# A longer schedule for the first tile's normalization, and four buffers for raw weight chunks in place of two

### What is the reference?

```python
# per batch element: x is 2048 x 1024
h = layernorm(x) * (1 + ca) + sa
q, k, v = rope(h @ Wq), rope(h @ Wk), h @ Wv       # 16 head pairs of 2 x 32, v of 64
for pair in range(16):
    w = softmax(q0 @ k0.T / sqrt(32)) - lam * softmax(q1 @ k1.T / sqrt(32))
    attn = w @ v
    attn = attn * rsqrt(mean(attn * attn) + 1e-5) * g * (1 - LAMBDA_INIT)
x = x + ga * (attn @ Wo)
h = layernorm(x) * (1 + cb) + sb
# ternary weights (scale: mean of |w|), activations rounded to 8 bits by row
x = x + gb * bitlinear(silu(bitlinear(h, w_gate)) * bitlinear(h, w_up), w_down)
```

### What does the change do?

Each duo gets a record (`Way`) of the steps at which its hops stand. For the second to fourth tiles it holds the same steps as before. For duos 0 to 6 `normalize` stands 12 steps after the duo's end in place of 9, the MS piece 20 in place of 12, and `attend` 33 in place of 20. For duo 7 they are 12, 18 and 26, so the O pieces of the first tile start at step 156 in place of 150. Two duos are then open at once, so odd duos of the first tile keep their result in `rtmp[0]` in place of `ua`. The raw weight chunks get four buffers, and each is asked for four chunks ahead of its use in place of two. WS and the last 16 chunks stand eight steps later.

```diff
@@ -121,6 +122,13 @@
 duo_end = lambda dd: 16 * dd + 16
 
 
+
+
+Way = namedtuple("Way", "sums rec rows use ms store load root spread result")
+WAY = [Way(3, 6, 8, 12, 20, 2, 4, 7, 9, 13)] * 7 + [Way(3, 6, 8, 12, 18, 1, 2, 4, 5, 8)]
+WAY += [Way(2, 4, 6, 9, 12, 1, 2, 4, 5, 8)] * (NQT * NDUO - 8)
+
+
 def _schedule():
 
 
@@ -141,15 +149,17 @@
         kind, f = key[0], key[1]
         after = lambda k, n: done[k] + n if k in done else None
         if kind == "MS":
-            return duo_end(f) + 12
+            return duo_end(f) + WAY[f].ms
         if kind == "WS":
-            return 113
+            return 121
         if kind == "O":
+            last = WAY[8 * f + 7]
+            first = 128 * (f + 1) + last.ms + last.result + 2
             if key[2] or not f:
-                return 128 * (f + 1) + 22 + key[2]
+                return first + key[2]
 
             rounded = after(("SC", f - 1), 13)
-            return rounded and max(128 * (f + 1) + 22, rounded)
+            return rounded and max(first, rounded)
         if kind == "M":
             return after(("O", f, 7), 2)
         if kind == "T":
@@ -338,8 +348,8 @@
     wds = [at(sa, f"wds{i}", [128, 4096], FP8) for i in range(2)]
 
     sw_ = ExitStack()
-    at(sw_, "wpad", [128, 20 * QT], F32)
-    wfp = [at(sw_, f"wfp{i}", [128, 2048], F32) for i in range(2)]
+    at(sw_, "wpad", [128, 12 * QT], F32)
+    wfp = [at(sw_, f"wfp{i}", [128, 2048], F32) for i in range(4)]
     wgt = at(sw_, "wgt", [128, 2048], BF16)
     wqn = [at(sw_, f"wqn{i}", [128, 2048], FP8) for i in range(2)]
     sw_.close()
@@ -354,6 +364,9 @@
     diag, hmx, s1b, scb = gs, th, meanS, rstd
 
     run = meanS
+
+
+    u_of = lambda dd: rtmp[0] if dd < 8 and dd % 2 else ua
 
     def pq(ic):
 
@@ -400,9 +413,9 @@
         return ("sum", n) if n < 48 else ("tern", n - 16)
 
 
-    quiet = [s for s in range(4, 150) if s % 8 != 7]
-
-    late = [s for s in quiet if s >= 115]
+    quiet = [s for s in range(4, 165) if s % 8 != 7]
+
+    late = [s for s in quiet if s >= 123]
 
     def wstep(n):
         return quiet[2 * n] if n < 48 else late[15 * (n - 48) // 8]
@@ -480,34 +493,34 @@
                 y.dma_start(bass.AP(dr["zscr"], 4096 * (n // 2 % 2) + 512 * (n % 2), [[1024, 4], [1, 512]]),
                             bass.AP(zs[n % 2], 0, [[32 * QT, 4], [1, QT]])).then_inc(sm(f"z_stored{n % 2}"), 16)
             for dd in range(max(0, s // 16 - 4), min(32, s // 16)):
-                i, e, ms = dd % 2, duo_end(dd), done[("MS", dd)]
-                if s == e + 2:
+                i, e, ms, way = dd % 2, duo_end(dd), done[("MS", dd)], WAY[dd]
+                if s == e + way.sums:
                     y.wait_ge(sm("z_stored0"), 16 * (dd + 1))
                     y.wait_ge(sm("z_stored1"), 16 * (dd + 1))
                     y.dma_start(zt[i][:].rearrange("p (r c) -> p r c", r=4),
                                 bass.AP(dr["zscr"], 4096 * i, [[8, 128], [1024, 4], [1, 8]])).then_inc(sm(f"zt_in{i}"), 16)
-                elif s == e + 4:
+                elif s == e + way.rec:
                     y.wait_ge(sm("rec_set"), dd + 1)
                     y.dma_start(bass.AP(dr["rscr"], 4096 * i, [[8, 128], [1024, 2], [1, 8]]),
                                 rec[:].rearrange("p (r c) -> p r c", r=2)).then_inc(sm("rec_stored"), 16)
-                elif s == e + 6:
+                elif s == e + way.rows:
                     y.wait_ge(sm("rec_stored"), 16 * (dd + 1))
                     if dd:
                         y.wait_ge(sm("ratio_used"), 2 * dd)
                     for r in range(2):
                         y.dma_start(rAB[64 * r:64 * (r + 1), :],
                                     bass.AP(dr["rscr"], 4096 * i + 1024 * r, [[0, 64], [1, 1024]])).then_inc(sm("ratio_in"), 16)
-                elif s == ms + 1:
+                elif s == ms + way.store:
                     y.wait_ge(sm("ms_set"), dd + 1)
                     y.dma_start(bass.AP(dr["mscr"], 4096 * i, [[512, 2], [1, 512]]),
                                 bass.AP(msS, 0, [[64 * QT, 2], [1, QT]])).then_inc(sm("ms_stored"), 16)
-                elif s == ms + 2:
+                elif s == ms + way.load:
                     y.wait_ge(sm("ms_stored"), 16 * (dd + 1))
                     y.dma_start(mt[:], bass.AP(dr["mscr"], 4096 * i, [[8, 128], [1, 8]])).then_inc(sm("mt_in"), 16)
-                elif s == ms + 4:
+                elif s == ms + way.root:
                     y.wait_ge(sm("y_set"), dd + 1)
                     y.dma_start(bass.AP(dr["yscr"], 4096 * i, [[8, 128], [1, 8]]), yt[:]).then_inc(sm("y_stored"), 16)
-                elif s == ms + 5:
+                elif s == ms + way.spread:
                     y.wait_ge(sm("y_stored"), 16 * (dd + 1))
                     if dd:
                         y.wait_ge(sm("attn_set"), dd)
@@ -629,30 +642,31 @@
                 load_sum((m + 5) // 2)
 
         def normalize(dd):
-            step = sm("norm_pool")
+            step, u = sm("norm_pool"), u_of(dd)
             g.wait_ge(sm("ratio_in"), 32 * (dd + 1))
             g.wait_ge(sm("z_copied"), 2 * dd + 2)
             if dd:
-
-                g.wait_ge(sm("attn_set"), dd)
                 g.wait_ge(sm("sqn_set"), dd)
+            if dd >= 2:
+
+                g.wait_ge(sm("attn_set"), dd - 1 if dd <= 8 else dd)
             for pl in range(2):
                 w, rows, cols = Ww[(2 * dd + pl) % 4], slice(64 * pl, 64 * (pl + 1)), slice(QT * pl, QT * (pl + 1))
-                g.tensor_tensor(ua[rows, :], w[0:64, :], rAB[0:64, cols], ALU.mult)
+                g.tensor_tensor(u[rows, :], w[0:64, :], rAB[0:64, cols], ALU.mult)
                 g.tensor_tensor(ub[rows, :], w[64:128, :], rAB[64:128, cols], ALU.mult).then_inc(sm("ratio_used"), 1)
             g.wait_ge(sm("ratio_used"), 2 * dd + 2)
-            g.tensor_tensor(ua[:], ua[:], ub[:], ALU.subtract).then_inc(step, 1)
+            g.tensor_tensor(u[:], u[:], ub[:], ALU.subtract).then_inc(step, 1)
             g.wait_ge(step, dd + 1)
             if dd:
                 g.wait_ge(sm("ms_mm"), dd)
-            g.tensor_tensor(sqn[:], ua[:], ua[:], ALU.mult).then_inc(sm("sqn_set"), 1)
+            g.tensor_tensor(sqn[:], u[:], u[:], ALU.mult).then_inc(sm("sqn_set"), 1)
 
         def load_w(n):
-            if n >= 2:
-                g.wait_ge(sm("w_used"), n - 1)
+            if n >= 4:
+                g.wait_ge(sm("w_used"), n - 3)
             c = wpiece(n)[1]
-            g.dma_start(wfp[n % 2][:] if c < 32 else wfp[n % 2][:].rearrange("p (i c) -> p i c", i=4),
-                        wchunk_src(c)).then_inc(sm(f"w_in{n % 2}"), 16)
+            g.dma_start(wfp[n % 4][:] if c < 32 else wfp[n % 4][:].rearrange("p (i c) -> p i c", i=4),
+                        wchunk_src(c)).then_inc(sm(f"w_in{n % 4}"), 16)
 
         def store_w(n):
             c = wpiece(n)[1]
@@ -683,7 +697,7 @@
             for n in range(64):
                 if wpiece(n)[0] == "tern" and s == wstep(n) + 1:
                     store_w(n)
-                if n >= 2 and s == wstep(n - 2) + 1:
+                if n >= 4 and s == wstep(n - 4) + 1:
                     load_w(n)
             for f in range(NQT):
                 if s == done[("O", f, 7)] + 1:
@@ -698,17 +712,17 @@
                         load_wd(8 * f + oc)
 
         g.wait_ge(sm("wsum_act"), 32)
-        load_w(0)
-        load_w(1)
+        for n in range(4):
+            load_w(n)
         for s in range(end_step + 1):
             for f in range(NQT):
                 if s == max(128 * (f + 1) + 4, done[("U", f - 1, NIC - 1)] + 1 if f else 0):
                     if f:
                         g.wait_ge(sm("u_mm"), NIC * f)
                     load_square(wob[:], "wo", "wo_in")
-            dd = (s - 9 - 16) // 16
-            if s == duo_end(dd) + 9 and 0 <= dd < 32:
-                normalize(dd)
+            for dd in range(NQT * NDUO):
+                if s == duo_end(dd) + WAY[dd].use:
+                    normalize(dd)
             weight_moves(s)
 
 
@@ -1115,8 +1129,8 @@
 
         def weight_piece(n):
             kind, c = wpiece(n)
-            w, x = c // 16, wfp[n % 2]
-            v.wait_ge(sm(f"w_in{n % 2}"), 16 * (n // 2 + 1))
+            w, x = c // 16, wfp[n % 4]
+            v.wait_ge(sm(f"w_in{n % 4}"), 16 * (n // 4 + 1))
             if kind == "sum":
                 v.reduce_sum(wsp[:, c:c + 1], x[:], axis=AX.X, apply_absolute_value=True).then_inc(sm("w_used"), 1)
                 return
@@ -1269,7 +1283,7 @@
             v.wait_ge(sm("sqn_set"), dd + 1)
             if dd >= 16:
                 v.wait_ge(sm("o_mm"), 8 * (dd // 8 - 1))
-            v.scalar_tensor_tensor(attnq[dd % 16][:], ua[:], gpcol[:, 0:1], rb[:], ALU.mult, ALU.mult).then_inc(sm("attn_set"), 1)
+            v.scalar_tensor_tensor(attnq[dd % 16][:], u_of(dd)[:], gpcol[:, 0:1], rb[:], ALU.mult, ALU.mult).then_inc(sm("attn_set"), 1)
 
 
         def residual1(f, oc):
@@ -1280,6 +1294,8 @@
```

(13 more changed lines are left out.)

### Where does the old version spend its time?

One profiled execution on the slowest core, in us unless ns is written; L12 is line 12 of the kernel. 1 busy time (PEld: TensorE's weight loads), 2 busy tenths in 40 slices (PEclk: granted clock), 3 DMA queues, 4 the chain that ended last, 5 costly groups with the idle time before them and its releaser, 6 DMA issues.

```text
span 2452.4 us, 36819 instructions; the slowest of 8 cores (2426.2 to 2452.4 us)
## 1 busy us (share of the span) xinstructions
PE 1911.1 (78%) x10793; PEld 647.4 (26%) x10952; DVE 1454.9 (59%) x2533; ACT 1375.5 (56%) x1519; POOL 574.8 (23%) x546
## 2 busy tenths in 40 slices
PE   2557896975568776889899789988988999496968
PEld 1123331211111121333223223332332333142423
DVE  3343786455536566666653766656365666668882
ACT  2233566876667655777777578776766777000100
POOL 3132562333333321112211112212111131300000
PEclk8778995556655576999989899998999999697979
DMA  9849886566677852333235323232542322251203
GB/s 195 168 71 225 269 275 208 183 203 211 193 224 226 217 158 58 88 103 89 56 104 154 92 71 106 89 71 70 150 115 69 98 86 63 48 184 39 77 1 112
DMA packets 174751, 319.95 MB, mean 130 GB/s; under 512 B 52380, under 2 KB 89500, under 8 KB 166112
## 3 DMA queue, kind: packets, MB, share of 16 engines
q0 software_dynamic: 55344, 190.86, 27.8%
q1 hardware_dynamic: 119216, 126.73, 19.1%
HBM read 301.77 MB, written 43.01 MB: 141 GB/s over the span
## 4 chain that ended last, share of the span: by engine, by line
PE 39%; DMA 19%; DVE 17%; issue 12%; ACT 5%; POOL 4%; SPq 2%; DVEq 1%; ACTq 0%; POOLq 0%
PE pm L860 7%; PE pv L860 6%; PE pv L837 5%; PE pb L824 4%; PE pz L840 3%; DMA wfp<-wd 3%; PE pm L874 3%; PE pv L874 2%; DMA zt<-zscr 2%; ACT eB L1027 2%; DMA wmb<-wmod 2%; PE pv L749 2%; DMA zscr<-zs 2%; DMA qd<-qo 1%; POOL ua L641 1%
## 5 line engine op out<-in xcount | busy, mean ns | idle before, releaser
L1025 ACT ACTIVATE eA<-pb,mneg 128x1024 bf16<-128x1024 f32 x512 | 572.3, 1118 | 453.6 <-PE pb L824 452.8
L1027 ACT ACTIVATE eB<-pb,mneg 128x1024 bf16<-128x1024 f32 x512 | 569.3, 1112 | 0.0
L837 PE MATMUL pv<-eA,vv 128*64 128x512 bf16 x1024 | 383.5, 463 | 105.6 <-POOL sqn L648 90.4
L824 PE MATMUL pb<-qq,kk 32*128 32x512 bf16 x2048 | 320.2, 441 | 97.4 <-ACT eB L1027 77.5
L838 PE MATMUL pv<-eB,vv 128*64 128x512 bf16 x1024 | 384.1, 463 | 0.0
L860 PE MATMUL pv<-xqt,wob 128*128 128x512 bf16 x985 | 246.8, 384 | 33.1 <-DVE xqt L1370 24.6
L860 PE MATMUL pm<-xqt,wob 128*128 128x512 bf16 x985 | 242.3, 379 | 16.4 <-DVE prod L1394 6.7
L840 PE MATMUL pz<-eA,c_o 128*32 128x512 bf16 x1024 | 234.1, 451 | 0.0
L840 PE MATMUL pz<-eB,c_o 128*32 128x512 bf16 x1024 | 233.9, 450 | 0.0
L641 POOL TENSOR_TENSOR ua<-Ww,rAB 64x512 f32<-64x512 f32 x64 | 111.1, 1736 | 520.5 <-DMA rAB<-rscr 518.0
L1046 ACT ACTIVATE th<-gs 128x512 f32<-128x512 f32 x128 | 80.9, 632 | 258.2 <-DVE gs L1383 258.0
(11 more groups left out here) (213 smaller groups left out, 2701.6 us busy)
## 6 DMA issues: line engine op xcount, KB each, us to landing
wfp<-wd POOLq DMA_DIRECT2D x32, 1024.0 KB, 7.7
xt<-wg POOLq DMA_DIRECT2D x16, 1024.0 KB, 11.3
xt<-wu POOLq DMA_DIRECT2D x16, 1024.0 KB, 7.2
kk<-kd SPq DMA_DIRECT2D x128, 128.0 KB, 3.1
wfp<-wg POOLq DMA_DIRECT2D x16, 1024.0 KB, 7.1
vv<-vd SPq DMA_DIRECT2D x64, 256.0 KB, 3.7
rAB<-rscr SPq DMA_DIRECT2D x64, 256.0 KB, 4.2
wfp<-wu POOLq DMA_DIRECT2D x16, 1024.0 KB, 8.4
```

Source lines behind the costliest of these rows:

```text
L824: ins = t.matmul(b[:, 512 * h:512 * (h + 1)], k[r:r + 32, ks], q[r:r + 32, :], start=True, stop=True, tile_position=(r, 0))
L837: t.matmul(pv0[0:64, :], va, a[:, hs], start=first, stop=last, tile_position=(0, 0))
L1025: s_.activation(eA[s % 2][:], pb0[:], AF.Exp, scale=float(SCAL), bias=mneg[:, 2 * p:2 * p + 1]).then_inc(sm("exp_a"), 1)
L1027: s_.activation(eB[s % 2][:], pb1[:], AF.Exp, scale=float(SCAL), bias=mneg[:, 2 * p + 1:2 * p + 2]).then_inc(sm("exp_b"), 1)
```

### How fast was the old version?

| | |
|---|---|
| median of 3 runs | 2447.32 us (2443.81 to 2461.01) |
| the profiled execution's own time | 2453.54 us |
| span of the profiled core (slowest) | 2452.4 us |
| PE busy | 1911.1 us, 78% |
| DVE busy | 1454.9 us, 59% |
| ACT busy | 1375.5 us, 56% |
| POOL busy | 574.8 us, 23% |
| DMA | 319.95 MB, mean 130 GB/s |

### Did it help?

New time over old: 0.9831, so faster.

The changed kernel takes 2410.26 us (median of 4 runs, 2401.72 to 2416.7) against 2449.11 us before (2443.81 to 2461.01). The ratio is 0.9831, with a 95% interval of 0.9802 to 0.9860: faster by 1.7%, some 39 us. The profiled execution itself took 2415.2 us.

The account below looks back on a forecast made before the run. The prediction took TensorE's uncovered first-tile waits for normalized duos and before O as setting the end: 2447 - 105 + 30 + 3 = 2375 us, likeliest 2378 us, with 8 chances in 10 for 2348 to 2415 us.

Parts of the forecast that it names:

- The direction, and where the time lies: First tile: TensorE's uncovered waits for the normalized duos, 90.4 us, shrink with later hop steps; faster by over 1%: 0.90.
- the four chunk buffers help a little: VectorE's chunk waits, 39.7 and 34.7 us for the last weight, push the hops back; four buffers shorten them.
- The 30 us of waits left or new: First tile: same bytes in less time, DMA share near 0.9, longer hops, 30 us of waits given back.
- The wait in front of the first O piece: First tile: one TensorE wait of 14.2 us before the first O piece, counted within the 104.6 us.
- The six steps' delay of O: O starts six steps later: 15 us, of which some 12 come back; 3 us in the sum.
- 105 were taken from the slowest core: First tile: 90.4 us of waits at MS pieces plus 14.2 us before O, 104.6 us on the path.
- the forecast's sum: Whole kernel: 2447 - 105 + 30 + 3 = 2375 us.
- likeliest case: Whole kernel: the single time held most probable, 2378 us.
- The strongest way to the other side: DMA engines saturate, chunks and hops delay VectorE and GpSimd as before, six steps are added: 2447 + 15, about 2460 us.

### Why was the prediction right, and where it was mis-sized?

**The direction, and where the time lies: right.** The forecast said that in the first tile TensorE stood still for the normalized duos (sqn, which the MS piece reads), with nothing to cover it, and that later hop steps would take these waits away. In steps 0 to 149, as the mean of the cores, the sqn waits went from 78.7 to 0.7 us, and these steps take 403.1 us in place of 459.2 us.

**The main cause: two limits of nearly the same height, both raised.** The forecast put the gain down to the hop steps, and had the four chunk buffers help a little. The runs showed a different thing. With the new hop steps alone the kernel took 2446.5 us against 2450.8 us (ratio 0.997), with the four buffers alone 2455.7 us (1.004), and only both together gave 0.983. So that the gain came is in part luck: by the forecast's reasons the hop steps alone would have brought most of it.

There are two loops. The first is a duo's chain of hops, from the duo's last exponential to the end of its normalization: 33 to 51 us before, by the mean over the cores for each of duos 0 to 7, where the MS piece stood 12 steps of about 2.5 us behind the duo's end, 30 us. The second is VectorE's program with the chunks of weights in it: with two buffers it waits for chunks in steps 0 to 149, 122.5 us before and 148.6 us with the hop steps alone, and every hop behind such a wait is late. With the hop steps alone the first loop grew to 36 to 73 us; with both changes it is 34 to 56 us, and the waits for chunks are under 1 us. Steps 0 to 149 took 459 us before, 449 us with the hop steps alone, 468 us with the buffers alone, and 403 us with both. Why the buffers alone made them longer was not looked into. The 0.997 of the hop steps alone also holds the later start of O, judged below: this kernel was 11.9 us ahead of before at step 182 and 0.7 us behind at the end. The hop steps alone without that delay were not run.

**What held the hop steps alone back was VectorE, not the place where TensorE waited.** With them alone TensorE waited 53.5 us for q, k and v, because SyncE executes in order and stood before hops that VectorE had not fed. A third buffer for q, k and v, asked for eight steps earlier, took that wait to nothing and won no time: 48.1 us for sqn and 22.9 us for the weight sums appeared, and step 149 was reached at 848.4 us in place of 848.8 us. VectorE was busy or waited for chunks for 416.7 of the 450.4 us of steps 0 to 149 there. The Trainium skill says in "DMA: Bandwidth & Descriptors", section "Anatomy of one DMA — SWDGE (gpsimd) path", that a DMA's semaphore wait happens on the issuing sequencer ahead of dispatch. The section is about DMAs that GpSimd issues, and the loads here are SyncE's. The trace agrees for them too: with the hop steps alone a load that stood in the program at step 57 was issued at step 62, behind hops that had waited.

**The 30 us of waits left or new: some 40 came, at a lower share of the DMA engines than forecast.** The forecast took them from DMA engines near a share of 0.9. The slowest core's share from 400 to 800 us rose from 0.68 to 0.77, and a chunk's load from 8.4 to 10.3 us in the mean. So loads did take longer, but whether that makes these waits was not shown. What came in steps 0 to 149 was 20.7 us of waits for q, k and v, and 5.8 us that are no such wait (TensorE was busy 12 us longer and had 6 us less of short waits): 78.0 won from sqn and 4.6 from WS, less 20.7 and 5.8, is 56.1 us. Step 0 came 2.4 us later, so the changed kernel's lead over the one before, by the mean start of the same step, was 53.7 us at step 149. These 20.7 us can't be had singly: with the third buffer in the full change they turned into 16.3 us of sqn waits and the ratio stayed at 0.983. What sets the pace of the tile once both changes are in stays open. The wait in front of the first O piece, 14.2 us on the slowest core and 12.6 in the mean, was counted as won as well. It did go, but the sqn waits between steps 149 and 200 grew from 9.3 to 20.5 us. 14.0 of these are for the first duo of the second tile, whose MS piece at step 156 now comes ahead of the O pieces and not among them.

**The six steps' delay of O: the step that failed.** The forecast priced it at 15 us less 12 that were to come back, so 3 us; no row or run showed the 12. It cost some 16 us behind step 182: the lead of 56.1 us at step 182 was 40.5 us at the end. With duo 7's hops as before, so that O starts at step 150 again, the lead was 50.3 us at step 182 and 50.9 us at the end. The later program had moved against hops that did not move. At step 268 and at the last duo the MS piece used to stand behind work of the down projection that covered the hops. Now that work begins later (step 265 in place of 259, and 524 in place of 521), the steps in front of the MS piece are empty and pass faster than the hops: steps 258 to 264 took 2.4 us each in place of 3.6 us. The MS piece of step 268 waits some 8 us that it did not wait before. Behind the last exponential TensorE's longest wait was 42.9 us in place of 9.7 us, and the stretch from there to the end went from 371.3 to 376.1 us (371.7 us with O at step 150). The 14.0 us at step 156 are gone with O at step 150 as well, so the delay may have cost more than 16 us. That run moved duo 7's hops together with O, and which of the two makes the wait at step 156 was not shown.

The sum in the mean of the cores: 95 us of waits went (78.0 for sqn, 4.6 for WS, 12.6 in front of O), where 105 were taken from the slowest core; 40 us were given back around the tile (20.7 + 5.8 + 2.4 + 11.2), where 30 were forecast; and the delay cost 16 us in place of 3. That leaves 39 us, as measured, where the forecast's sum had 72 and its likeliest case 69. The delay is the largest of the three errors, 13 us; the other two are 10 us each.

**The strongest way to the other side** was that saturated DMA engines would hold up chunks and hops for as long as before. It did not come; no run here reached it.

### What carries over to other kernels?

When a wait is the end of a chain that passes through several in-order engines, look at what each of these engines waits for before you move the chain's deadline: here VectorE's waits for weight chunks, 149 us with the hop steps alone, kept most of the gain, and likewise the chain's 12 steps kept the gain of the buffers. Moving the stalled operand's load earlier only moves the stall, as long as the engine that sets the pace is the same; a change that does nothing alone may be half of one that works. And if latencies are laid out in steps, moving a block of filler work by some steps changes how long the steps beside it last: check every wait that this work had covered, down to the tail.

### What did the runs show that was not expected?

- An engine that is far from full set the pace. VectorE was busy 207.18 of the 400 us from 400 to 800 us before (slowest core), and with the hop steps alone, as the mean of the cores, it was busy 266.4 us and waited 148.6 us for chunks in the 448.6 us of steps 0 to 149. The Trainium skill's "Perfetto Trace Analysis", section "Identifying the Most-Contended Engine", would optimize the engine with the highest occupancy first, and judges TensorE's headroom by other measures than its busy time. Of the other engines ScalarE was the fullest in that stretch, with 287.50 us, and the change that helped did not touch its work. What led to VectorE was to follow the waits: ScalarE's for TensorE, TensorE's for sqn, and from there the chain.
- The same page of the Trainium skill says in its section "Optimization Strategy" that a repeated gap on the engine that should be full can mean too few buffers. The trace agrees by half: the gaps of 8 to 21 us at the MS pieces (slowest core) did not shrink by the additional buffers alone, with which the sqn waits of the cores' mean were 82.8 us in place of 78.7; but without these buffers the time saved there came back in other waits.
- The granted clock did not follow the denser work. From 400 to 800 us the slowest core had 0.59 before and 0.58 after, though TensorE's busy time rose from 297.98 to 343.06 us. In ten of the twenty windows of 20 us it was 0.50, the 1.2 GHz level, before and after alike; stretches of exponentials at their full pace of 8 in 20 us stood at 0.50 too.
